# Attention sums that stay transposed and come back through DRAM as channel rows

## The chip, the cores and the metric

One core of one Trainium2 chip. Times are device microseconds of the whole program, one launch; the figure to predict is the median of the runs.

## The reference

A macaron block on x of 8 x 1024 x 256 (8192 rows), float32:

```python
x = x + 0.5 * ffn(layernorm(x))
x = x + attn(layernorm(x))
x = x + 0.5 * ffn(layernorm(x))
```

`ffn` is itself an attention over small groups and a mixture of 8 experts; the change doesn't touch it. `attn` has 16 heads of 16 channels over 8 sequences of 1024 positions:

```python
qkv = x @ W_attn.T + b_attn
att = q @ k.T / sqrt(16) + rel_bias          # by distance, 32 buckets
att = softmax(where(causal, att, -inf))
y = (att @ v) @ W_proj.T + b_proj
```

## The kernel before, in words

The program is a row of stages, with a barrier of all engines between two of them: constants, the first ffn, the projections to q, k and v (`attention_qkv`), attention (`attention_core`), the output projection (`attention_out`), the second ffn. The change concerns attention and the output projection.

Attention runs over 32 units: one sequence and four heads each. For unit n three things go on at once. **Scores of the next unit**: PE multiplies 32 query blocks by keys (`scores`, L2006) into one of two PSUM pairs, and DVE adds the bias and takes the minimum per query over the keys (L2297); the scores are negated, so this is the softmax's maximum. The 32 steps fall into two halves: the first four query blocks of the four heads, and the last four. After each half DVE transposes its 16 minima per partition (L2305), POOL splits them in four operations into three bf16 parts (`parts`, L2354 to L2361), and SP stores these to DRAM in four small DMAs (L1958), waits until they have landed, and loads them back as three more rows under the queries (L1962). This is `rows(n + 1, half)`. **Probabilities of this unit**: PE multiplies keys by queries again, with those three rows, into 36 tiles of up to 512 columns (`tile`, L2023); ACT seeds the tiles near the diagonal with the bias (L2203) and takes exp (L2212). Tiles 0 to 9 are half 0, and tile 10 is the first of half 1: it waits for the load of `rows(n, 1)`. **Sums**: PE multiplies values by probabilities in ten groups (`weigh_v`, L2045) into a bank that has, for each head, 32 rows: 16 channels, the sum of the probabilities in row 16, and nothing. ACT copies the bank to SBUF once per half (`copy_o`, L2219). Then PE turns it back to position rows with four transposes (`turn_back`, L2056) into a score bank, and DVE takes the reciprocal of the sums (L2310) and multiplies (L2312) into `vall`. The table `SEQ` places the two turns in the order of the 32 score steps, and `free` finds for each user of a score bank which earlier user must have left it.

The order on every engine is written out by hand, and so is SP's queue: for unit n the 22 loads of queries, keys and bias of unit n + 2 (L1588, L1594, L1600), `rows(n + 1, 0)`, four bias loads that wait for DVE's last half (`near`, L1605), and `rows(n + 1, 1)`.

The projection takes 16 groups of 512 positions: POOL copies the heads of a group side by side (L2414), PE transposes (L2430), ACT and DVE copy out of PSUM (L2456, L2474), PE multiplies with the weights (L2446), DVE adds bias and residual rows that SP has loaded (L2404), and ACT stores them (L2464).

Of the kernel before, what the change touches and what calls it, by code (L numbers as in the profile page):

```python
# [76 lines left out]
class Phase(ExitStack):  # L77
# [7 lines left out]
    def sb(self, name, shape, dt=F32):  # L85
        return self.enter_context(self.core.nc.sbuf_tensor(f"{self.name}_{name}", shape, dt))
# [1480 lines left out]
class Ahead:  # L1567


    def __init__(self, core, ph, qd, kd, neard, neardT):  # L1570
        self.core, self.qd, self.kd, self.neard, self.neardT = core, qd, kd, neard, neardT
        self.qst = ph.sb("qst", [KROWS, 3, 2, HG, T // 2], BF16)
        self.kst = ph.sb("kst", [KROWS, 3, HG, T], BF16)
        self.bias = ph.sb("bias", [P, HG, T])
        self.biasT = ph.sb("biasT", [P, 3, HG, 2 * P])
        self.vb = ph.sb("vb", [P, 3, QB, HG, 32])

        def sem(name):
            return core.ctx.enter_context(core.nc.semaphore("ahead_" + name))
# [24 lines left out]
    def load_near(self, queue, n, hh):  # L1604
        queue.dma_start(self.bias[:, hh, T - 2 * P:T], self.neard[bass.ds(n % NHG * HG + hh, 1), :, P:3 * P].rearrange(  # L1605
            "h p k -> p (h k)")).then_inc(self.s_near[hh], 16)

# [269 lines left out]
def attention_core(core, pre, lowd, vall):  # L1877
# [15 lines left out]
    def step(s):  # L1893
# [3 lines left out]
    TURN_BEFORE = {30: 0, 11: 1}  # L1897
    SEQ = [x for s in range(STEPS + 1) for x in
           ([("turn", TURN_BEFORE[s])] if s in TURN_BEFORE else []) + ([("step", s)] if s < STEPS else [])]
    ROUND = len(SEQ)  # L1900

    with Phase(core, "attn") as ph:
        qst, kst, bias, biasT, vb = pre.qst, pre.kst, pre.bias, pre.biasT, pre.vb
        s_load, s_bT, s_near, s_vz, s_one, s_bz = pre.s_load, pre.s_bT, pre.s_near, pre.s_vz, pre.s_one, pre.s_bz
        probT = ph.sb("probT", [P, 2, HG, 512])
        oT = ph.sb("oT", [P, HW])
        low = ph.sb("low", [P, 2, 32])
        lowT = ph.sb("lowT", [P, 2, 32])
        lowr = ph.sb("lowr", [P, 2, 32])
        lowp = ph.sb("lowp", [P, 2, 3, 32], BF16)  # L1910
        rinv = ph.sb("rinv", [P, 2, HALF, HG])
        s_part = [ph.sem("part0"), ph.sem("part1")]
        s_lowd = [ph.sem("lowd0"), ph.sem("lowd1")]
        s_row = [ph.sem("row0"), ph.sem("row1")]
        s_fin = [ph.sem("fin0"), ph.sem("fin1")]
        (s_vb, s_lz, s_S, s_low, s_lowT, s_chain, s_ST, s_exp, s_PV, s_Osb, s_Y, s_rinv,
         s_marked, s_seed) = (
            ph.sem(x) for x in ("vb", "lz", "S", "low", "lowT", "chain", "ST", "exp", "PV", "Osb",
                                "Y", "rinv", "marked", "seed"))
        LOADS = 16 * 3 * len(Q_PARTS)  # L1920
        score = [core.ps[:, 0:2, :].rearrange("p a b -> p (a b)"), core.ps[:, 2:4, :].rearrange("p a b -> p (a b)")]
        tbank = [core.ps[:, 4 + i, :] for i in range(3)]
        obank = core.ps[:, 7, :]

        def after(n, u):

            return n + 1, (u + 1) % 3

        def before(n, u):

            return n - 1, (u + 2) % 3

        def last(n):
            return isinstance(n, int) and n == NU - 1

        block = ph.block()

        @block.sync
        def _(sp):
            def load(n, u):  # L1940
                if not under(n, 3):
                    sp.wait_ge(s_ST, NT * (n - 2))
                pre.load_queries(sp, n, u)
                pre.load_keys(sp, n, u)
                pre.load_biasT(sp, n, u)

            def near(n):

                for hh in range(HG):
                    if not under(n, 1):  # L1950
                        sp.wait_ge(s_low, STEPS * (n - 1) + STEPS // 2 + (hh + 1) * HALF)
                    pre.load_near(sp, n, hh)

            def rows(n, u, half):

                sp.wait_ge(s_part[half], n + 1)
                for quad in range(4):
                    sp.dma_start(lowd[bass.ds(n * 2 + half, 1), :, :].rearrange(  # L1958
                        "o s (c q r) -> o q c s r", q=4, r=32)[:, quad, :, :, :].rearrange("o c s r -> (o c) s r"),
                        lowp[quad * 32:quad * 32 + HALF * HG, half, :, :]).then_inc(s_lowd[half], 16)  # L1960
                sp.wait_ge(s_lowd[half], 64 * n + 64)
                sp.dma_start(qst[K6:KROWS, u, half, :, :].rearrange("s h t -> s (h t)"),  # L1962
                             lowd[bass.ds(n * 2 + half, 1), :, :].rearrange("o s t -> (o s) t")
                             ).then_inc(s_row[half], 16)

            rows(0, 0, 0)
            near(1)
            rows(0, 0, 1)

            def body(n, u):  # L1970
# [8 lines left out]
            thirds(NU, body)  # L1979

        @block.tensor
        def _(pe):
            def free(n, k):

                for m, at in [(n, x) for x in range(k - 2, -1, -2)] + [(n - 1, x) for x in range(ROUND - 2 + k % 2, -1, -2)]:
                    if isinstance(m, int) and m < 0:
                        pe.wait_ge(s_low, STEPS - 1 + k % 2)
                        return
                    kind, x = SEQ[at]
                    if kind == "step" and not last(m):  # L1990
                        pe.wait_ge(s_low, STEPS * (m + 1) + x + 1)
                        return
                    if kind == "turn" and not (x == 1 and under(m, 1)):
                        pe.wait_ge(s_fin[x], m + 1 - x)
                        return

            def scores(n, u, s, k, now=None):
                if now is not None:
                    free(now, k)
                half, hh, ii = step(s)  # L2000
                if s == 0:
                    pe.wait_ge(s_load[u], (n - u) * (LOADS // 3) + LOADS)
                w = (half * HALF + ii + 1) * P
                for a in range(0, w, 512):
                    e = min(w, a + 512)
                    mm = nc.tensor.matmul(score[k % 2][:, a:e], qst[0:K6, u, half, hh, ii * P:(ii + 1) * P],  # L2006
                                          kst[0:K6, u, hh, a:e], start=True, stop=True)
                mm.then_inc(s_S, 1)

            def tile(n, u, t):  # L2010
                _, _, half, near, pieces = TILE[t]
                if t == 0:
                    pe.wait_ge(s_row[0], 16 * n + 16)
                if t == FIRST[HALF1]:
                    pe.wait_ge(s_row[1], 16 * n + 16)
                if near:
                    pe.wait_ge(s_seed, SEEDED[NT] * n + SEEDED[t + 1])
                elif not (under(n, 1) and t < 3):
                    pe.wait_ge(s_exp, NT * n + t - 2)
                at = 0  # L2020
                for k, (hh, j, qb, nb) in enumerate(pieces):
                    x = (qb - half * HALF) * P
                    mm = nc.tensor.matmul(tbank[t % 3][:, at:at + nb * P], kst[:, u, hh, j * P:(j + 1) * P],  # L2023
                                          qst[:, u, half, hh, x:x + nb * P], start=(k == 0 and not near), stop=False,
                                          skip_group_check=True)
                    at += nb * P
                mm.then_inc(s_ST, 1)

            def weigh_v(n, u, g):
                pe.wait_ge(s_exp, NT * n + FIRST[g + 1])  # L2030
                half = GROUPS[g][0][0]
                if g == 0:
                    pe.wait_ge(s_vb, n + 1)
                if g == HALF1 or g == 0 and not under(n, 1):
                    pe.wait_ge(s_Osb, 2 * n + half)
# [529 lines left out]
```

## Time and profile before

| | us |
|---|---|
| median of 3 runs | 2480.76 (2478.89 to 2487.64) |
| span of the profiled execution | 2478.3 |
| first ffn, constants and q, k, v | 0 to 861 |
| attention | 861 to 1830 |
| output projection | 1830 to 1903 |
| second ffn | 1903 to 2478 |

| engine | busy, share of the span |
|---|---|
| PE | 2203.6 us, 89% |
| DVE | 1930.9 us, 78% |
| ACT | 1570.7 us, 63% |
| POOL | 911.8 us, 37% |

The page gives no time outside the span, which lies 0.6 us below the fastest run and 2.5 below the median; the profiled execution's own time is taken as those 2.5 us more than its span. The shares over the whole span are averages of stages with different limits; they say nothing about attention, where POOL rests and PE, DVE and ACT are all nearly full.

### The profile page before, as it was taken

The numbers are of one execution on the slowest core, as the hardware profiler recorded it, in microseconds if no ns is written. First come the engines' busy times: TensorE is split into PE (matmuls) and PEld (weight loads), VectorE is DVE, ScalarE is ACT, GpSimd is POOL, SyncE is SP. The second block draws the span as 40 slices with busy tenths as digits, with TensorE's granted clock in tenths as the row PEclk, the third lists the DMA queues.
The fourth block names the chain that finished last, engine by engine and source line by source line (L and its number), as shares of the span: only waits on it lengthen the run. The fifth ranks groups of instructions, "written<-read, shape, count | busy, mean of one in ns | idle before, by whom it ended". The sixth has DMA issues, their size and how long they took to land. (4 is left out here: it accounts for less than half of the span.)

```text
span 2478.3 us, 47227 instructions
## 1 busy us (share of the span) xinstructions
PE 2203.6 (89%) x15156; PEld 1303.2 (53%) x15156; DVE 1930.9 (78%) x5492; ACT 1570.7 (63%) x3207; POOL 911.8 (37%) x1158
## 2 busy tenths in 40 slices
PE   6999997977489899999999999999987999999473
PEld 4666665865255434444444444444456566666363
DVE  4777776489498789989889889989836577777496
ACT  2555553266244459999999999999951455554264
POOL 1587786036354400000000000000011377787266
PEclk8999998999699979999999999999998999999797
DMA  4233353866277425554444445544236023232773
GB/s 121 77 128 112 103 196 107 276 198 187 85 207 204 143 60 93 99 97 90 94 88 90 89 94 98 95 97 89 53 104 211 18 86 103 94 108 68 227 230 103
DMA packets 233752, 298.78 MB, mean 121 GB/s; under 512 B 43150, under 2 KB 181457, under 8 KB 232867
## 3 DMA queue, kind: packets, MB, share of 16 engines
q1 hardware_dynamic: 206483, 235.82, 37.5%
q0 software_dynamic: 17152, 50.49, 5.4%
q10 hardware_dynamic: 9872, 9.45, 1.2%
q8 instruction: 124, 2.03, 0.4%
q14 instruction: 121, 0.99, 0.1%
HBM read 203.36 MB, written 100.60 MB: 123 GB/s over the span
## 5 line engine op out<-in xcount | busy, mean ns | idle before, releaser
L2297 DVE CUSTOM_DVE_ANT_0 banks<-banks,ahead_bias 128x128 f32<-128x128 f32 (+7 forms) x1024 | 760.7, 777 | 93.3 <-PE banks L2006 80.1
L2212 ACT ACTIVATE attn_probT<-banks 128x512 f32<-128x512 f32 x1152 | 623.1, 608 | 71.6 <-PE banks L2023 61.1
L2006 PE MATMUL banks<-ahead_kst,ahead_qst 96*128 96x512 bf16 (+3 forms) x1536 | 425.9, 337 | 12.0 <-DVE attn_low L2297 7.2
L2023 PE MATMUL banks<-ahead_qst,ahead_kst 99*128 99x256 bf16 (+3 forms) x2176 | 394.7, 280 | 6.7 <-ACT banks L2203 1.3
L2354 POOL CAST attn_lowp<-attn_lowT 128x32 bf16<-128x32 f32 x64 | 13.4, 209 | 847.4 <-DVE attn_lowT L2305 847.4
L2045 PE MATMUL banks<-attn_probT,ahead_vb 128*32 128x256 f32 (+3 forms) x4352 | 315.5, 400 | 8.6 <-ACT attn_probT L2212 8.0
L2203 ACT COPY banks<-ahead_biasT 128x512 f32<-128x512 f32 x480 | 281.2, 611 | 16.8 <-PE banks L2061 7.1
L2006 PEld LDWEIGHTS banks<-ahead_kst,ahead_qst 96*128 96x128 bf16 x1536 | 118.9, 97 | 264.8 <-DVE attn_low L2297 175.1
L2023 PEld LDWEIGHTS banks<-ahead_qst,ahead_kst 99*128 99x128 bf16 x2176 | 180.5, 97 | 140.1 <-ACT attn_probT L2212 43.2
L441 PE MATMUL banks<-ffn_xT,winT 128*128 128x512 f32 x512 | 247.9, 607 | 4.6 <-DVE ffn_w L758 1.7
L983 POOL TENSOR_TENSOR ffn_w1T<-ffn_ring,own 128x512 f32<-128x512 f32 x128 | 134.4, 1063 | 160.8 <-PE banks L478 91.6
L1395 PE MATMUL banks<-ffn_w,ffn_xT 128*128 x576 | 146.5, 412 | 48.0 <-ACT banks L1242 47.6
L2045 PEld LDWEIGHTS banks<-attn_probT,ahead_vb 128*32 128x32 f32 x4352 | 107.5, 109 | 139.7 <-ACT attn_probT L2212 71.8
L1395 PEld LDWEIGHTS banks<-ffn_w,ffn_xT 128*128 128x128 f32 x576 | 115.8, 206 | 72.5 <-issue 55.5
L623 ACT ACTIVATE ffn_w<-banks,ffn_qk_b 128x512 f32<-128x512 f32 x64 | 44.0, 687 | 170.4 <-PE banks L441 170.4
L2297 DVE DVE_READ_ACCUMULATOR2_ANT attn_low<- 128x1 f32 x1024 | 145.0, 142 | 0.0
L973 POOL DMA_INDIRECT disp<-ffn_ring,ffn_slot x128 | 127.8, 998 | 39.2 <-issue 30.5
L752 DVE COPY ffn_ring<-banks 128x512 f32<-128x512 f32 x128 | 87.2, 681 | 55.9 <-PE banks L478 55.6
L441 PEld LDWEIGHTS banks<-ffn_xT,winT 128*128 128x128 f32 x512 | 91.2, 193 | 74.1 <-issue 63.1
L498 PE MATMUL banks<-woutT,ffn_w1T 128*128 128x264 f32 x512 | 127.7, 394 | 2.2 <-ACT banks L605 2.1
L453 PE MATMUL banks<-winT,ffn_xT 128*128 128x264 f32 x512 | 128.0, 393 | 1.0 <-DVE ffn_ring L775 1.0
L1201 POOL DMA_INDIRECT x<-ffn_ring,ffn_inv x72 | 77.4, 1075 | 127.8 <-DVE ffn_inv L1497 93.3
(262 smaller groups left out, 3910.5 us busy)
## 6 DMA issues: line engine op xcount, KB each, us to landing
ffn_ring<-disp SPq DMA_DIRECT2D x144, 257.0 KB, 3.2
ahead_qst<-qparts SPq DMA_DIRECT2D x384, 64.0 KB, 2.9
ahead_kst<-kparts SPq DMA_DIRECT2D x192, 128.0 KB, 5.2
ffn_ring<-in_L_attn_x_dram SPq DMA_DIRECT2D x32, 512.0 KB, 4.7
ffn_w<-in_L_ffn_w_dram SPq DMA_DIRECT2D x16, 1024.0 KB, 9.3
ahead_bias<-neard SPq DMA_DIRECT2D x128, 128.0 KB, 2.1
ahead_biasT<-neardT SPq DMA_DIRECT2D x128, 128.0 KB, 5.7
ffn_ring<-x SPq DMA_DIRECT2D x32, 512.0 KB, 4.7
```

Source lines behind the costliest of these rows:

```text
L441: mm = nc.tensor.matmul(bank[QK], core.winT[:, k, j * P:(j + 1) * P], xT[:, u, k, :], start=(k == 0), stop=(k == KB - 1))
L453: mm = nc.tensor.matmul(bank[VA + t % 2][:, 0:CN], xT[:, u, k, t * P:(t + 1) * P], core.winT[:, k, 2 * C:3 * C + NE], start=(k == 0), stop ...
L498: mm = nc.tensor.matmul(bank[VA + t % 2][:, 0:CN], oT[:, k, t * P:(t + 1) * P], core.woutT[:, k, :], start=False, stop=(k == KB - 1), skip ...
L973: pool.indirect_dma_start(disp, bass.IndirectOffsetOnAxis(ap=slot[:, i:i + 1], axis=0), rb[:, n % 3, t, :], None).then_inc(s_disp[n % 3], 16)
L983: nc.gpsimd.tensor_tensor(prob[:, t % 2, :, :].rearrange("p (b j) (l i) -> p b (j l) i", b=2, i=16), over(mine, 16, 3), wide_own, ALU.mult ...
L1395: mm = nc.tensor.matmul(part, xT[:, u, k, t * P:(t + 1) * P], w12[:, k, bass.ds(e * C, C)], start=False, stop=(k == KB - 1), skip_group_ch ...
L2006: mm = nc.tensor.matmul(score[k % 2][:, a:e], qst[0:K6, u, half, hh, ii * P:(ii + 1) * P], kst[0:K6, u, hh, a:e], start=True, stop=True)
L2023: mm = nc.tensor.matmul(tbank[t % 3][:, at:at + nb * P], kst[:, u, hh, j * P:(j + 1) * P], qst[:, u, half, hh, x:x + nb * P], start=(k == ...
L2045: mm = nc.tensor.matmul(obank[32 * hh:32 * hh + 32, x:x + nb * P], vb[:, u, j, hh, :], probT[:, g % 2, i, at:at + nb * P], start=hh not in ...
L2203: nc.scalar.copy(tbank[t % 3].rearrange("p (a c) -> p a c", a=4 if len(pieces) == HG else 2), near).then_inc(s_seed, 1)
L2212: nc.scalar.activation(probT[:, g % 2, i, 0:w], tbank[t % 3][:, 0:w], ACT.Exp, scale=-1.0).then_inc(s_exp, 1)
L2297: nc.vector.tensor_tensor_reduce(out=part, in0=part, in1=bias[:, hh, T - w:T], scale=1.0, scalar=BIG, op0=ALU.add, op1=ALU.min, accum_out= ...
```

## The change

ACT's copy of the sums now goes into one of two halves of `back.oT`, and nothing is turned back. SP stores it to DRAM (`od`). When a unit's two halves have landed, SP loads the 16 channel rows of its four heads into 64 partitions of what was `vall` (`yT`: one column per position, one partition per channel) and the four rows of probability sums, as 128x32, into `sums`. POOL raises them to the power -1, SP stores them (`invd`) and loads them back so that each head's row stands in 16 partitions (`spread`), and POOL multiplies. The steps are spread over three units: unit n's sums are loaded and inverted in the body of unit n + 1, and multiplied in that of n + 2. The projection then has its transposed operand already. The last two units' steps run at the start of the projection, which keeps eight buffers of residual rows in place of four.

```diff
+class Back:
...
+    def load(self, queue, n):
+        for half in range(2):
+            queue.wait_ge(self.s_ost[half], 16 * n + 16)
+        rows, cols = self.place(n)
+        heads = self.od[n, :, :].rearrange("(h r) t -> h r t", r=32)
+        queue.dma_start(self.yT[rows, cols], heads[:, 0:AD, :]).then_inc(self.s_raw[n % 2], 16)
+        if n:
+            queue.wait_ge(self.s_inv, n)
+        queue.dma_start(self.sums[:, :], heads[:, AD, :]).then_inc(self.s_sums, 16)
+
+    def store_inverse(self, queue, n):
+        queue.wait_ge(self.s_inv, n + 1)
+        queue.dma_start(self.invd[n, :, :], self.sums[:, :]).then_inc(self.s_invd, 16)
+
+    def load_spread(self, queue, n):
+        queue.wait_ge(self.s_invd, 16 * n + 16)
+        if n:
+            queue.wait_ge(self.s_norm, n)
+        queue.dma_start(self.spread[self.place(n)[0], :],
+                        over(self.invd[n, :, :], AD, 1)).then_inc(self.s_spread, 16)
+
+    def invert(self, pool, n):
+        pool.wait_ge(self.s_sums, 16 * n + 16)
+        if n:
+            pool.wait_ge(self.s_invd, 16 * n)
+        self.core.nc.gpsimd.tensor_tensor(self.sums[:, :], self.sums[:, :], self.minus[:, :], ALU.pow).then_inc(self.s_inv, 1)
+
+    def normalise(self, pool, n):
+        pool.wait_ge(self.s_spread, 16 * n + 16)
+        pool.wait_ge(self.s_raw[n % 2], 16 * (n // 2) + 16)
+        rows, cols = self.place(n)
+        self.core.nc.gpsimd.tensor_tensor(self.yT[rows, cols], self.yT[rows, cols], self.spread[rows, :],
+                                          ALU.mult).then_inc(self.s_norm, 1)
...
-                if not (isinstance(n, int) and n + 2 >= NU):
-                    load(n + 2, (u + 2) % 3)
-                if not last(n):
-                    rows(*after(n, u), 0)
-                if not (isinstance(n, int) and n + 2 >= NU):
-                    near(n + 2)
-                if not last(n):
-                    rows(*after(n, u), 1)
+            if prev:
+                back.store(sp, n - 1, 1)
+            if nxt2:
+                load(n + 2, (u + 2) % 3)
+            if nxt:
+                rows(*after(n, u), 0)
+            if prev:
+                sp.wait_ge(s_vb, n + 1)
+                back.load(sp, n - 1)
+            back.store(sp, n, 0)
+            if nxt2:
+                near(n + 2, range(HG - 1))
+            if prev:
+                back.store_inverse(sp, n - 1)
+            if nxt2:
+                near(n + 2, (HG - 1,))
+            if nxt:
+                rows(*after(n, u), 1)
+            if prev:
+                back.load_spread(sp, n - 1)
...
-            def turn_back(n, half, k, now=None):
...
-            def finish(n, half, k):
...
-                    values(*after(n, u))
-                    parts(n + 1, 0)
-                    parts(n + 1, 1)
+                values(*after(n, u))
+            if n >= 2:
+                pool.wait_ge(s_vb, min(n + 2, NU))
+                back.normalise(pool, n - 2)
+                pool.wait_ge(back.s_norm, n - 1)
+            if not last(n):
+                parts(n + 1, 0)
+            if n >= 1:
+                back.invert(pool, n - 1)
+                pool.wait_ge(back.s_inv, n)
+            if not last(n):
+                parts(n + 1, 1)
...
+    for n in range(NG):
+        b, first = n // 2, n % 2 * GT * P
+        pe.wait_ge(back.s_norm, NHG * (b + 1))
...
```

In SP's queue, attention, one unit before (`lowd` and `ahead_qst<-lowd` are the two DMAs of `rows`, `ahead_bias` is `near`):

```order
L1958 DMA lowd<-attn_lowp 16x3x32 x4
L1962 DMA ahead_qst<-lowd 3x2048
L1588 DMA ahead_qst<-qparts 16x4x512 x12
L1594 DMA ahead_kst<-kparts 16x4x1024 x6
L1600 DMA ahead_biasT<-neardT 128x256 x4
L1958 DMA lowd<-attn_lowp 16x3x32 x4
L1962 DMA ahead_qst<-lowd 3x2048
L1605 DMA ahead_bias<-neard 128x256 x4
```

and one unit of the change, after the same two DMAs of the second `rows` (`od` is the store of sums, `attention_vall<-od` the channel load, `proj_sums<-od` the load of sums, `invd` the store of the inverse, `proj_spread` its load):

```order
L1654 DMA proj_spread<-invd 64x1x1024
L1634 DMA od<-proj_oT 128x512
L1588 DMA ahead_qst<-qparts 16x4x512 x12
L1594 DMA ahead_kst<-kparts 16x4x1024 x6
L1600 DMA ahead_biasT<-neardT 128x256 x4
L2010 DMA lowd<-attn_lowp 16x3x32 x4
L2014 DMA ahead_qst<-lowd 3x2048
L1641 DMA attention_vall<-od 64x1x1024
L1644 DMA proj_sums<-od 128x1x32
L1634 DMA od<-proj_oT 128x512
L1605 DMA ahead_bias<-neard 128x256 x3
L1648 DMA invd<-proj_sums 128x32
```

Behind these come the fourth `ahead_bias` load and the next second `rows`. So six more DMAs stand between one unit's second `rows` and the next one's, and the store of the inverse, which waits for POOL, stands ahead of it.

In POOL's order, one unit before (from the second split to the next first one):

```order
L2354 CAST attn_lowp<-attn_lowT 128x32
L2356 TENSOR_TENSOR attn_lowr<-attn_lowT,attn_lowp 128x32
L2359 CAST attn_lowp<-attn_lowr 128x32
L2361 TENSOR_TENSOR attn_lowp<-attn_lowr,attn_lowp 128x32
L2345 COPY ahead_vb<-attention_vall 128x32x16
L2354 CAST attn_lowp<-attn_lowT 128x32
```

and of the change, from the inversion (`proj_sums`) on:

```order
L1661 TENSOR_TENSOR proj_sums<-proj_sums,proj_minus 128x32
L2374 CAST attn_lowp<-attn_lowT 128x32
L2376 TENSOR_TENSOR attn_lowr<-attn_lowT,attn_lowp 128x32
L2379 CAST attn_lowp<-attn_lowr 128x32
L2381 TENSOR_TENSOR attn_lowp<-attn_lowr,attn_lowp 128x32
L2365 COPY ahead_vb<-attention_vall 128x32x16
L1667 TENSOR_TENSOR attention_vall<-attention_vall,proj_spread 64x1024
L2374 CAST attn_lowp<-attn_lowT 128x32
```

The inversion stands ahead of the second split, and the multiplication ahead of the first.

## Rows read from the trace of the kernel before

**Rows 1.** Busy us by stage: PE, PEld, DVE, ACT, POOL (instructions); clock, DMA share, GB/s.

```profile
890.00:1820.00 930.00, 908.77 (x8190) 403.38 (x8188) 814.35 (x2170) 873.60 (x1680) 74.24 (x283) 1.00 0.46 88
1830.00:1903.00 73.00, 71.07 (x384) 63.44 (x384) 55.35 (x64) 9.38 (x16) 16.58 (x16) 0.98 0.69 224
```

**Rows 2.** Table of waits, attention 890 to 1815 us: total us, times, longest.

```profile
ACT attn_probT L2212 <- PE banks L2023: 36.8, 66, 1.0
...
ACT attn_probT L2212 <- PE banks L2045: 9.6, 31, 0.3
```

**Rows 3.** Timeline of SP's queue: start us, us, line, transfer, count.

```profile
101.87 0.59 SPq L387 DMA_DIRECT2D neard<-relrow  x1
...
1302.64 1.73 SPq L1958 DMA_DIRECT2D lowd<-attn_lowp  x4
...
1305.72 6.80 SPq L1588 DMA_DIRECT2D ahead_qst<-qparts  x12
...
1317.28 1.83 SPq L1958 DMA_DIRECT2D lowd<-attn_lowp  x4
...
1323.49 7.33 SPq L1605 DMA_DIRECT2D ahead_bias<-neard  x4
...
1331.94 0.32 SPq L1958 DMA_DIRECT2D lowd<-attn_lowp  x1
```

**Rows 4.** SP's own waits, attention 890 to 1815 us.

```profile
SPq L1605 <- DVE attn_low L2297: 175.1, 68, 5.2
...
SPq L1958 <- POOL attn_lowp L2361: 57.5, 33, 15.6
```

**Rows 5.** Timeline of POOL in one unit.

```profile
1301.48 0.21 POOL L2354 CAST attn_lowp<-attn_lowT 128x32 bf16<-128x32 f32 x1 [17.50 <-DVE attn_lowT L2305]
...
1330.79 0.21 POOL L2354 CAST attn_lowp<-attn_lowT 128x32 bf16<-128x32 f32 x1 [17.50 <-DVE attn_lowT L2305]
```

**Rows 6.** Timelines of PE, ACT, DVE: turns, tile 10, ACT's gaps, last turn.

```profile
1307.15 0.66 PE L2056 MATMUL banks<-ident,attn_oT 128*128 128x128 f32 x4
...
1309.06 0.60 PE L2023 MATMUL banks<-ahead_qst,ahead_kst 99*128 99x128 bf16 x5
...
1309.19 2.55 ACT L2212 ACTIVATE attn_probT<-banks 128x512 f32<-128x512 f32 x5 [0.34 <-PE banks L2023]
...
1328.73 0.60 ACT L2212 ACTIVATE attn_probT<-banks 128x512 f32<-128x512 f32 x1 [0.31 <-PE banks L2045]
...
1829.50 0.42 DVE L2312 TENSOR_TENSOR attention_vall<-banks,attn_rinv 128x256 f32<-128x256 f32 x1
```

**Rows 7.** Timeline of PE and its weight loads in the projection.

```profile
1834.69 3.62 PE L2446 MATMUL banks<-wprojT,proj_yT 128*128 128x256 f32 x16
...
1843.24 3.32 PEld L2446 LDWEIGHTS banks<-wprojT,proj_yT 128*128 128x128 f32 x16
...
1843.35 3.62 PE L2446 MATMUL banks<-wprojT,proj_yT 128*128 128x256 f32 x16
...
1847.68 3.62 PE L2446 MATMUL banks<-wprojT,proj_yT 128*128 128x256 f32 x16
```

**Rows 8.** Busy us by window while a table copy runs alone; columns as above.

```profile
200.00:202.00 2.00, 2.00 (x15) 1.35 (x16) 1.83 (x9) 2.00 (x6) 1.84 (x4) 1.00 0.26 91
```

**Rows 9.** Table of DMA issues: KB each, median us from issue to landing.

```profile
ahead_bias<-neard SPq DMA_DIRECT2D x128, 128.0 KB, 2.1
...
const_embT<-in_L_attn_rel_emb_dram SPq DMA_DIRECT2D x1, 2.0 KB, 2.6
```

**Rows 10.** Groups of instructions, POOL: busy us, mean ns.

```profile
L953 POOL TENSOR_TENSOR ffn_ring<-ffn_ring,row_ln_g 128x1024 f32<-128x1024 f32 x30 | 65.4, 2180 | 3.2 <-ACT ffn_ring L579 3.2
...
L934 POOL TENSOR_TENSOR ffn_ring<-ffn_ring,mhalf 128x4 f32<-128x4 f32 x32 | 33.2, 1038 | 2.7
...
L2356 POOL TENSOR_TENSOR attn_lowr<-attn_lowT,attn_lowp 128x32 f32<-128x32 f32 x64 | 15.6, 244 | 5.2
...
L936 POOL TENSOR_TENSOR ffn_ring<-ffn_ring 128x4 f32<-128x4 f32 x32 | 6.5, 204 | 2.5
```

More of the change, by code:

```diff
@@ L2382, in attention_out @@
-def attention_out(core, x, vall, out):
+    qst, kst, bias, biasT, vb = pre.qst, pre.kst, pre.bias, pre.biasT, pre.vb
+    s_load, s_bT, s_near, s_vz, s_one, s_bz = pre.s_load, pre.s_bT, pre.s_near, pre.s_vz, pre.s_one, pre.s_bz
+    probT = ph.sb("probT", [P, 2, HG, 512])
+    low = ph.sb("low", [P, 2, 32])
+    lowT = ph.sb("lowT", [P, 2, 32])
+    lowr = ph.sb("lowr", [P, 2, 32])
+    lowp = ph.sb("lowp", [P, 2, 3, 32], BF16)
+    s_part = [ph.sem("part0"), ph.sem("part1")]
+    s_lowd = [ph.sem("lowd0"), ph.sem("lowd1")]
@@ new lines, in attention_core, with after @@
+    s_row = [ph.sem("row0"), ph.sem("row1")]
+    (s_vb, s_lz, s_S, s_low, s_lowT, s_chain, s_ST, s_exp, s_PV, s_marked, s_seed) = (
+        ph.sem(x) for x in ("vb", "lz", "S", "low", "lowT", "chain", "ST", "exp", "PV", "marked", "seed"))
+    s_Osb = back.s_Osb
+    LOADS = 16 * 3 * len(Q_PARTS)
+    score = [core.ps[:, 0:2, :].rearrange("p a b -> p (a b)"), core.ps[:, 2:4, :].rearrange("p a b -> p (a b)")]
+    tbank = [core.ps[:, 4 + i, :] for i in range(3)]
+    obank = core.ps[:, 7, :]
+    def after(n, u):
+        return n + 1, (u + 1) % 3
@@ new lines, in _, with minimum, turn_low, body @@
+    @block.vector
+    def _(dve):
+        def minimum(n, s):
+            half, hh, ii = step(s)
+            i = half * HALF + ii
+            if s < HALF * HG and ii == 0:
+                dve.wait_ge(s_near[hh], 16 * n + 16)
+            wait_apart(dve, s_S, STEPS * n + s + 1)
+            w = (i + 1) * P
+            part = score[s % 2][:, 0:w]
+            c = hh * HALF + ii
+            nc.vector.tensor_tensor_reduce(out=part, in0=part, in1=bias[:, hh, T - w:T], scale=1.0,
+                                           scalar=BIG, op0=ALU.add, op1=ALU.min,
+                                           accum_out=low[:, half, c:c + 1]).then_inc(s_low, 1)
+        def turn_low(n, half):
+            dve.wait_ge(s_low, STEPS * n + STEPS // 2 * (half + 1))
+            if not under(n, 1):
+                dve.wait_ge(s_part[half], n)
+            nc.vector.transpose(lowT[:, half, :], low[:, half, :]).then_inc(s_lowT, 1)
+        nc.vector.memset(low[:, :, :], 0.0).then_inc(s_lz, 1)
+        dve.wait_ge(s_bz, HG)
+        dve.wait_ge(s_lz, 1)
+        for s in range(STEPS):
+            minimum(0, s)
+            if s == STEPS // 2 - 1:
+                turn_low(0, 0)
+        turn_low(0, 1)
+        def body(n, u):
+            if not last(n):
+                for s in range(STEPS):
+                    minimum(n + 1, s)
+                    if s == STEPS // 2 - 1:
+                        turn_low(n + 1, 0)
+                turn_low(n + 1, 1)
+        thirds(NU, body)
@@ new lines, in attention_out, with _, load @@
+    xr = ph.sb("xr", [P, XR, GT, C])
+    s_load = [ph.sem(f"load{i}") for i in range(XR)]
+    s_store = [ph.sem(f"store{i}") for i in range(XR)]
+    s_xb, s_ops, s_osb = (ph.sem(x) for x in ("xb", "ops", "osb"))
+    bank = [core.ps[:, i, :] for i in range(8)]
+    block = ph.block()
+    @block.sync
+    def _(sp):
+        def load(n):
+            v, turns = n % XR, n // XR
+            if turns:
+                sp.wait_ge(s_store[v], 16 * turns)
+            sp.dma_start(xr[:, v, :, :], rows[n, :, :, :]).then_inc(s_load[v], 16)
+        for n in range(XR // 2):
+            load(n)
+        back.load(sp, NU - 1)
+        for n in range(XR // 2, XR):
+            load(n)
+        back.store_inverse(sp, NU - 1)
+        back.load_spread(sp, NU - 1)
+        for n in range(XR, NG):
+            load(n)
```

941 lines of the change are left out of this document (408 added, 533 removed).

## Prediction

> **What bounds the kernel now.** I read five views, from coarse to fine. The busy time by stage comes first [rows 1]: the attention stage runs from about 861 to 1830 us, the projection from 1830 to 1903 us, and they are the two stages that the change touches. In the attention stage PE, ACT and DVE are all near full (909, 874 and 814 of 930 us), POOL does almost nothing (74 us) and the DMA engines are half used (0.46). The table of waits [rows 2] says what an attention unit could gain at all: ACT, with no long stall, idles only 36.8 + 9.6 us, that is 46.4 / 31.6 units = 1.5 us of a 29.3 us unit. So even a perfect removal of the turn-back work is worth at most some 45 us. The queue of SP is the third view [rows 3]: one unit of DMA issues, in program order. Its own waits [rows 4] say how much of it is slack. POOL's timeline [rows 5] gives the period: the same cast starts at 1301.48 and at 1330.79 us, 29.31 us apart. What the reader is to see is that one loop closes through these queues. SP's second half of the minima (four small stores, a wait, a load, from 1302.64 us) feeds tile 10 of the unit, at 1309.06 us on PE [rows 6]; tile 10 and what follows give DVE its last minimum, POOL splits the minima in four operations from 1330.79, and SP begins again at 1331.94.
>
> **What the change takes away.** Eight transposes a unit on PE and a reciprocal and a product on DVE for each half go. PE's four take 0.66 us each time [rows 6], and the ACT waits that lie behind the two sets are those of 0.34 and 0.31 us [rows 6]: 0.65 us a unit, 20 us over the stage, if nothing else takes their place. ACT's copy stays. At the end of the stage the last turn, which ends with DVE's product at 1829.92 [rows 6], is replaced by one DMA issue: 1 us.
>
> In the projection, POOL's copies, PE's transposes and both PSUM copies go. A group now takes 4.33 us on PE (1843.35 to 1847.68), of which 16 matmul records at the pace of their weight loads, 3.32 us and the step to the next one, are 3.4 [rows 7]. 16 x 0.9 = 14 us, and the first matmul need not wait for copy, transposes and evacuation (1834.69 [rows 7], in a stage that starts at 1830): 4 us. DVE's 55.35 us of the stage lose 16 of 64 operations [rows 1], so it stays under 55. DMA is the cover that could run out: 0.69 of 73 us [rows 1] is 50 us of transfers for a stage that would last 55. So 18 us at best, 8 if the transfers pace it; I take **17 us**, as 50 is still below 55.
>
> **What the change adds, and where.** Per unit SP issues six more DMAs: two stores of 256 KB, the channel load of 256 KB, the sums (16 KB), the inverse, the spread (256 KB). The order rows show where: between the two halves of the minima, in the loop above. And POOL's inversion now stands ahead of the second split on POOL, and the inverse's store ahead of the second half of the minima on SP. So whoever waits for the sums holds back tile 10 of the next unit. SP's slack is 175.1 + 57.5 us in 31 units [rows 4], 7.5 us a unit, of which POOL's four operations (1.15) are no slack. I therefore sum the loop as it must run if SP never waits for compute:
>
> - second half of the minima, 1302.64 to 1305.72: 3.08 [rows 3]
> - spread issue 0.59, as for the table copy with the same kind of four-row source; store issue 0.43, a quarter of the 1.73 us that four small stores take (both [rows 3]): 1.02
> - 22 loads of the unit after next, 1305.72 to 1317.28: 11.56 [rows 3]
> - first half of the minima, whose stores land behind those loads, 1317.28 to 1323.49: 6.21 [rows 3]
> - from the channel load's issue to the sums' landing: 5.45 (below)
> - the inversion: p (below)
> - POOL's four operations to SP's next start, 1330.79 to 1331.94: 1.15 [rows 3, 5]
>
> Together **28.5 us + p** against 29.31 now. The store of half 0 and three bias loads are issued while SP waits for the sums; the inverse's store and the fourth bias load (0.7 us) lie beside POOL's four operations.
>
> The landing: a 128 KB load that all queues share lands 2.1 us after its issue [rows 9]; of that about 0.35 is data, at four times the 91 GB/s below, so 1.75 is fixed. The channel load's source has four heads as its outer dimension. The table copy with a four-row source runs alone at 91 GB/s with 0.26 of the DMA engines [rows 8], so 256 KB take 2.85 us. The sums go behind it in 128 short runs; the only such row, a transposed load of 2 KB in many short runs, lands after 2.6, 0.85 over the fixed part [rows 9]. 1.75 + 2.85 + 0.85 = 5.45. The other end is a load on all engines and sums that don't queue behind it: 0.65 of issue + 2.6 = 3.25. I take 5.45, since the source has the four-row form of the slow row. On this the Trainium skill speaks against the change ("DMA: Bandwidth & Descriptors", "Why a DMA increments its semaphore by 16 and not by 1"): a DMA uses the largest number of engines up to 16 that divides the slowest dimension of both sides, which is four here. The trace agrees, with 0.26 of the engines busy. With all engines the loop would be 2.2 us shorter and the time 66 us lower.
>
> The inversion p: POOL raises 128x32 values to a power. The trace has powers on 128x4 only: 1.038 us, against 0.204 for a plain product of the same shape; a plain 128x32 takes 0.244 [rows 10]. If what the power adds (0.834) is per element, 0.209 each, p = 0.244 + 32 x 0.209 = **6.92 us**. If it is a fixed cost, p = 1.08. These are the two ends. I take the upper: a plain operation grows by 0.04 us from 4 to 32 elements, so the 0.834 is the arithmetic of the power itself, and nothing in the rows shows a fixed cost of that size on POOL. The Trainium skill ("GPSIMD Engine Reference", "Instruction dispatch") says that such an instruction is an ordinary loop over elements in the core's own code, which speaks for the upper end; no run so far shows it for a power.
>
> POOL's product of 64x1024 is taken at the 2.18 us of 128x1024 [rows 10]; it stands ahead of the first split, which SP reaches five microseconds later, so it hides. If that cover went it would add up to 2.2 us to the first half of the minima. The stores and the spread take DMA time in the first part of the unit, where the share is low; nothing waits for them inside a unit but ACT's next copy, a unit later. In the projection the last unit's inversion is needed only by group 14, 48 us in.
>
> **The sum.** Loop 28.5 + 6.92 = 35.4 us, 6.1 above 29.31. It closes for units 1 to 30: 30 x 6.1 = +183 us. Less 17 in the projection and 1 at the end of attention: +165. The removed turns give nothing, since ACT now waits for SP. The span of the profiled execution is 2478.3 us; the median of the runs, 2480.8, lies 2.5 above it. 2480.8 + 165 = **2646 us**. This case's own range: the loop's terms to within 1.2 us each way, 2600 to 2680.
>
> **Rivals.**
> *The power has a fixed cost.* Against: the rows above. For: nothing was measured at 32. Then p = 1.08, the loop 29.6, 0.3 over today's, +8 us in attention, -18: 2471; with the same 1.2 us on the loop, and the compute bound below, 2435 to 2500.
> *The sums come early and the compute bound returns (the faster side).* If the channel load spreads over all engines, or the sums pass it, and p is small, the loop is 26.3 + 1.1 = 27.4 us. It decides from the point where loop and p together fall below the compute period: p + landing under 5.6 us. Then ACT's 0.65 us a unit is won: 2480.8 - 20 - 18 = 2443, 2425 to 2455. For it: the load's write side has 64 partitions. Against: the four-row copy.
> *The power's cost grows, but less than in proportion* (p of 2.5 to 5.5), or grows in full while the sums come early (33.2 - 29.3 = 3.9 us a unit): 2500 to 2595.
>
> **Chances.** Full loop 0.56, partial 0.15, fixed cost 0.19, early sums 0.10. A difference under 0.5% (12 us) is about what a measurement of this kernel can't tell from none; faster than 2468 is all of the early sums and 0.10 of the fixed cost, together 0.20; within, 0.07 of the fixed cost; slower, the rest, 0.73. The range takes in the full loop, the partial case and all but the lowest part of the other two: 2440 to 2675.
>
> **What would show it.** In the profile after: POOL's power on 128x32 near 6.9 us (near 1.1 and the forecast is wrong); POOL's cast 35 us apart from unit to unit; PE idle at tile 10 for several microseconds with SP's small load of the minima as its releaser; SP waiting on POOL for the inverse; projection near 56 us. It is wrong if the unit stays below 30 us, or if the sums land in 3 us.

## The result, and the profile after

| | us |
|---|---|
| median of 4 runs before | 2484.18 (2478.89 to 2487.64) |
| median of 4 runs after | 2784.07 (2778.07 to 2788.64) |
| ratio after / before | 1.1209, 95% interval 1.1186 to 1.1233 |
| span of the profiled execution after | 2776.3 |
| attention before, after | 969 (861 to 1830), 1280.7 (861 to 2141.7) |
| output projection before, after | 76.4, 63.7 |

The change makes the kernel 300 us slower; the forecast was 165 us slower, and the time lies above its range. The stages say where: attention is 311.7 us longer and the projection, from SP's first load of it to SP's first load of the second ffn, is 12.7 us shorter; together +299. (Before, these two loads were issued at 1830.19 and 1906.55 us.)

The busy time by stage, of the attention units and of the projection; the columns are those of [rows 1].

```profile
890.00:2120.00 1230.00, 960.01 (x7863) 410.80 (x7860) 782.85 (x2044) 885.68 (x1655) 305.28 (x340) 0.85 0.54 93
2141.70:2205.40 63.70, 55.97 (x256) 48.39 (x256) 40.33 (x48) 0.00 (x0) 10.11 (x3) 1.00 0.88 279
```

ACT was busy for 94% of the stretch of [rows 1] and is for 72% of this one, DVE for 64% where it had 88%. So the stage isn't full of work any more: something makes everybody wait.

The waits of the attention stage, from the tables of SP, POOL, DVE and ACT (us in total, times, longest):

```profile
SPq L1648 <- POOL proj_sums L1661: 284.8, 30, 10.4
SPq L2014 <- DMA lowd<-attn_lowp: 257.8, 63, 9.3
...
SPq L1605 <- DVE attn_low L2332: 9.4, 11, 5.0
...
POOL proj_sums L1661 <- DMA proj_sums<-od: 519.3, 30, 19.2
...
DVE banks L2332 <- DMA ahead_bias<-neard: 212.8, 29, 10.5
...
ACT attn_probT L2247 <- PE banks L2075: 304.7, 194, 6.4
```

In [rows 4] SP waited 175.1 us for DVE. That is 9.4 now: SP waits for the inverse, for its own small stores to land, and hardly for the compute engines. POOL in turn waits for the sums. This is the closed loop of the forecast. The third wait to notice is new and was in no step of it: DVE stands 7.3 us before the first bias load of 29 units.

One turn of the loop, SP's queue (start us, us, line, transfer, count), answers to [rows 3]:

```profile
1401.45 0.32 SPq L1648 DMA_DIRECT2D invd<-proj_sums  x1
1401.82 0.43 SPq L1605 DMA_DIRECT2D ahead_bias<-neard  x1
1402.66 2.47 SPq L2010 DMA_DIRECT2D lowd<-attn_lowp  x4
...
1406.50 0.54 SPq L1654 DMA_DIRECT2D proj_spread<-invd  x1
1407.08 0.47 SPq L1634 DMA_DIRECT2D od<-proj_oT  x1
1407.59 5.59 SPq L1588 DMA_DIRECT2D ahead_qst<-qparts  x12
...
1418.06 1.73 SPq L2010 DMA_DIRECT2D lowd<-attn_lowp  x4
1427.10 0.25 SPq L2014 DMA_DIRECT2D ahead_qst<-lowd  x1
1427.46 0.53 SPq L1641 DMA_DIRECT2D attention_vall<-od  x1
1428.04 0.51 SPq L1644 DMA_DIRECT2D proj_sums<-od  x1
1428.60 0.48 SPq L1634 DMA_DIRECT2D od<-proj_oT  x1
1429.12 1.81 SPq L1605 DMA_DIRECT2D ahead_bias<-neard  x3
1440.31 0.32 SPq L1648 DMA_DIRECT2D invd<-proj_sums  x1
```

and POOL's timeline of the same turn, which answers to [rows 5]:

```profile
1401.49 0.21 POOL L2374 CAST attn_lowp<-attn_lowT 128x32 bf16<-128x32 f32 x1
...
1414.47 2.36 POOL L1667 TENSOR_TENSOR attention_vall<-attention_vall,proj_spread 64x1024 f32<-64x1024 f32 x1 [11.29 <-issue]
...
1434.86 5.43 POOL L1661 TENSOR_TENSOR proj_sums<-proj_sums,proj_minus 128x32 f32<-128x32 f32 x1 [16.83 <-DMA proj_sums<-od]
1440.35 0.21 POOL L2374 CAST attn_lowp<-attn_lowT 128x32 bf16<-128x32 f32 x1
```

The terms of the forecast's sum can be read off as differences: 1402.66 to 1406.50 is the second half of the minima, 1407.59 to 1418.06 the 22 loads, 1418.06 to 1427.46 the first half, 1427.46 to 1434.86 the landing of the sums, and to 1440.31 the inversion and the issue of its store. This turn is one of the shorter ones, 38.86 us from cast to cast; the 28 turns in which SP still loads a later unit lie between 38.0 and 43.2. The table below has the means over 26 of them (27 for the turn itself), for this kernel and for the experiments, each from the same events on SP and POOL.

The table of DMA issues, attention of after (KB each, median us from issue to landing); [rows 9] had 2.1 for the bias loads of the whole run:

```profile
ahead_bias<-neard SPq DMA_DIRECT2D x120, 128.0 KB, 6.2
attention_vall<-od SPq DMA_DIRECT2D x31, 256.0 KB
```

### The profile page after: what moved, and what is told of

Its sections match the earlier page's. It is cut to its first block and busy times, and to the rows that moved or that the text cites. A ratio compares the mean times of both kernels' runs of the same rounds, so it can differ in the third digit from the quotient of the medians.

```text
span 2776.3 us, 46608 instructions
## 1 busy us (share of the span) xinstructions
PE 2249.3 (81%) x14770; PEld 1298.6 (47%) x14772; DVE 1883.6 (68%) x5348; ACT 1586.4 (57%) x3191; POOL 1145.2 (41%) x1207
## 5 line engine op out<-in xcount | busy, mean ns | idle before, releaser
L2247 ACT ACTIVATE attn_probT<-banks 128x512 f32<-128x512 f32 x1152 | 633.5, 603 | 333.4 <-PE banks L2075 329.3
L2058 PE MATMUL banks<-ahead_kst,ahead_qst 96*128 96x512 bf16 (+3 forms) x1536 | 465.0, 366 | 184.2 <-DVE attn_low L2332 182.5
L2075 PE MATMUL banks<-ahead_qst,ahead_kst 99*128 99x256 bf16 (+3 forms) x2176 | 438.2, 303 | 87.6 <-DMA ahead_qst<-lowd 82.1
L1661 POOL TENSOR_TENSOR proj_sums<-proj_sums,proj_minus 128x32 f32<-128x32 f32 x32 | 173.6, 5426 | 532.7 <-DMA proj_sums<-od 519.3
L2097 PE MATMUL banks<-attn_probT,ahead_vb 128*32 128x256 f32 (+3 forms) x4352 | 348.1, 434 | 7.2 <-ACT attn_probT L2247 4.0
L2058 PEld LDWEIGHTS banks<-ahead_kst,ahead_qst 96*128 96x128 bf16 x1536 | 130.0, 104 | 440.3 <-DVE attn_low L2332 344.7
L2075 PEld LDWEIGHTS banks<-ahead_qst,ahead_kst 99*128 99x128 bf16 x2176 | 197.2, 104 | 245.7 <-DMA ahead_qst<-lowd 89.9
L1667 POOL TENSOR_TENSOR attention_vall<-attention_vall,proj_spread 64x1024 f32<-64x1024 f32 x32 | 75.5, 2361 | 376.6 <-issue 355.6
L2097 PEld LDWEIGHTS banks<-attn_probT,ahead_vb 128*32 128x32 f32 x4352 | 114.1, 116 | 171.6 <-issue 76.6
```

Source lines behind the costliest of these rows:

```text
L1661: self.core.nc.gpsimd.tensor_tensor(self.sums[:, :], self.sums[:, :], self.minus[:, :], ALU.pow).then_inc(self.s_inv, 1)
L2058: mm = nc.tensor.matmul(score[s % 2][:, a:e], qst[0:K6, u, half, hh, ii * P:(ii + 1) * P], kst[0:K6, u, hh, a:e], start=True, stop=True)
L2097: mm = nc.tensor.matmul(obank[32 * hh:32 * hh + 32, x:x + nb * P], vb[:, u, j, hh, :], probT[:, g % 2, i, at:at + nb * P], start=hh not in ...
L2247: nc.scalar.activation(probT[:, g % 2, i, 0:w], tbank[t % 3][:, 0:w], ACT.Exp, scale=-1.0).then_inc(s_exp, 1)
```

## The experiments

All are the changed kernel with one thing altered, except where two are named. The mean terms, in us a unit:

| term | forecast | change | E1 | E2 | E3 | E4 | E7 | E8 |
|---|---|---|---|---|---|---|---|---|
| second half of the minima | 3.08 | 3.83 | 3.13 | 3.63 | 3.83 | 3.91 | 3.13 | 3.69 |
| spread and store, issue | 1.02 | 1.09 | 1.09 | 1.28 | 1.12 | 1.26 | 1.10 | 1.09 |
| 22 loads | 11.56 | 11.64 | 12.14 | 10.78 | 11.81 | 10.86 | 12.17 | 12.01 |
| first half of the minima | 6.21 | 9.68 | 8.85 | 6.80 | 9.09 | 6.88 | 8.93 | 8.94 |
| issue to landing of the sums | 5.45 | 7.44 | 7.50 | 7.53 | 3.83 | 3.80 | 2.19 | 6.33 |
| inversion | 6.92 | 5.45 | 0.28 | 5.45 | 5.45 | 5.45 | 5.45 | 5.45 |
| POOL's split, to SP's next start | 1.15 | 1.20 | 1.20 | 1.32 | 1.35 | 1.32 | 1.20 | 1.20 |
| sum | 35.39 | 40.33 | 34.19 | 36.79 | 36.48 | 33.48 | 34.17 | 38.71 |
| turn of the loop, from POOL | | 40.39 | 34.20 | 36.81 | 36.53 | 33.50 | 34.22 | 38.74 |

The seven terms lie end to end, so they add up to the turn by construction. That next to no wait for another engine hides in the change's terms is shown by its table of waits: of SP's waits for compute engines, 284.8 us are for the inversion and 44.7, most of it, for POOL's split, which are terms of their own; DVE has 9.4 and PE 5.3 us in some 30 units. (In E7 the sums are issued 0.58 us ahead of the channel load, and the terms are counted from there.)

**E1, no inversion.**

```diff
-  ... self.sums[:, :], self.minus[:, :], ALU.pow)
+  ... self.sums[:, :], self.minus[:, :], ALU.mult)
```

> The change with the power replaced by a plain product of the same two operands: the inversion is left out, so the sums are not reciprocals; everything else stays. Loop theory (the unit is as long as SP's chain of DMAs, with the inversion in it): the inversion goes from 5.43 us to about 0.25, the unit from 38.9 to 33.7, 30 x 5.2 = 155 us less than the change: near 2629. Rival (the lower granted clock, 0.85 instead of 1.00, and DVE's 7 us waits for bias loads make the unit long, the inversion lies beside them): under 1 us a unit, 2755 to 2784.

Measured 2610.7 us, ratio to before 1.0502 (1.0478 to 1.0526): 173 us less than the change. The loop theory holds, the clock and DVE's waits are not the bound: taking 5.17 us from POOL took 6.2 from the unit, where the rival allowed under 1. Both halves of the minima shrank along with it, by 0.83 and 0.70 us, and the 22 loads grew by 0.50.

**E2, the spread on all engines.** The source's repeats become its outer dimension.

```diff
-                        over(self.invd[n, :, :], AD, 1) ...
+                        over(self.invd[n, :, :], AD, 0) ...
```

> The change with the spread load's source written with the 16 repeats as its outer dimension and the four heads inside, so that it can go to all DMA engines; the channels then get the sums of other heads, which leaves the result wrong and the work the same. Theory (a load on a quarter of the engines fills their queues, and the small stores of the minima wait behind it): the first half of the minima goes from 9.4 us back towards the 6.2 of before, 30 x 3 = 90 us less: near 2695. Rival (the total of the bytes does it, DMA share 0.56 against 0.46): no change beyond 0.5%, 2770 to 2798.

Measured 2689.9, 1.0838 (1.0820 to 1.0856): 94 us less. SP's queue in E2:

```profile
1418.19 1.83 SPq L2010 DMA_DIRECT2D lowd<-attn_lowp  x4
1424.08 0.25 SPq L2014 DMA_DIRECT2D ahead_qst<-lowd  x1
1424.44 0.54 SPq L1641 DMA_DIRECT2D attention_vall<-od  x1
```

From the first of the four 3 KB stores to the next issue behind their load it takes 6.25 us here against 9.40 in the rows above, though nothing between the spread and them was changed. The bytes are the same in both kernels; the order of the spread's dimensions is what differs. The spread itself comes sooner too: POOL's product, which waits for it, starts 3.69 us after the spread's issue (mean), 8.85 in the change.

**E3, the channel load and the sums on all engines.**

```diff
-        queue.dma_start(self.yT[rows, cols], heads[:, 0:AD, :]) ...
+        queue.dma_start(self.yT[rows, cols], heads[:, 0:AD, :].rearrange("h r t -> r h t")) ...
-        queue.dma_start(self.sums[:, :], heads[:, AD, :]) ...
+        queue.dma_start(self.sums[:, :], heads[:, AD, :].rearrange("h (c k) -> c h k", k=HG * T // P)) ...
-        queue.dma_start(self.invd[n, :, :], self.sums[:, :]) ...
+        queue.dma_start(self.invd[n, :, :].rearrange("h (c k) -> c h k", k=HG * T // P), self.sums[:, :]) ...
```

> The change with the channel load in channel-major order and the sums in chunk-major order, so that both have 16 or more rows in their outer dimension; the spread load is as in the change. The channels then meet the sums of other heads, so the result is wrong and the work the same. Theory (queues of a quarter of the engines): the sums land 4 us after the channel load's issue instead of 7.4, the second half of the minima takes 3.1 instead of 3.84, DVE's wait for the bias loads shrinks from 7 us: 30 x 4 = 120 us less, near 2665. Rival (total of the bytes): no change beyond 0.5%, 2770 to 2798.

Measured 2672.6, 1.0753 (1.0713 to 1.0792): 112 us less. The sums land 3.83 us after the channel load's issue. The table of DMA issues of E3:

```profile
ahead_bias<-neard SPq DMA_DIRECT2D x108, 128.0 KB, 2.8
attention_vall<-od SPq DMA_DIRECT2D x28, 256.0 KB, 3.6
```

The bias loads, which queue behind the channel load, land in 2.8 us where they took 6.2 (and 6.3 in E2, which left the channel load as it was). Not as expected: the second half of the minima stayed at 3.83.

**E4, both.** E2 and E3 together; POOL permutes the columns of W_proj once, with the constants.

```diff
...
+            nc.gpsimd.tensor_copy(wperm[:, :, :].rearrange("p m (e d h) -> p (m e) d h", h=HG, d=AD),
+                                  wraw[:, 14:16, :].rearrange("p m (e h d) -> p (m e) d h", h=HG, d=AD))
...
```

> Both loads and the sums on all engines; yT is channel-major inside a unit and the columns of W_proj are permuted to it once, by one POOL copy in the constants' stage. Theory: 3 + 4 us a unit less, 30 x 7 = 210, near 2575; the loop is then 31.9 us a unit, still over the 29.3 of the kernel before. Rival (total of the bytes): 2770 to 2798. If one of the two loads alone does it, this run equals that one.

Measured 2586.6, 1.0419 (1.0402 to 1.0437): 198 us less, near the 94 + 112 of the two alone. DVE's wait for the bias loads falls from 212.8 to 13.0 us, as the table of waits of E4 shows:

```profile
DVE banks L2340 <- DMA ahead_bias<-neard: 13.0, 12, 3.5
```

**E5, the inversion one unit later**, with the transfers of the change. SP stores the inverse behind the 22 loads and issues the spread behind the first half; POOL splits both halves first.

```diff
+            if n >= 2:
+                back.store_inverse(sp, n - 2)
             if nxt:
                 rows(*after(n, u), 0)
+            if n >= 2:
+                back.load_spread(sp, n - 2)
             if prev:
...
                 back.load(sp, n - 1)
             back.store(sp, n, 0)
             if nxt2:
-                near(n + 2, range(HG - 1))
-            if prev:
-                back.store_inverse(sp, n - 1)
-            if nxt2:
-                near(n + 2, (HG - 1,))
+                near(n + 2, range(HG))
             if nxt:
                 rows(*after(n, u), 1)
-            if prev:
-                back.load_spread(sp, n - 1)
...
+                parts(n + 1, 0)
+                parts(n + 1, 1)
...
             if n >= 2:
...
                 back.normalise(pool, n - 2)
...
-            if not last(n):
-                parts(n + 1, 0)
             if n >= 1:
                 back.invert(pool, n - 1)
...
-            if not last(n):
-                parts(n + 1, 1)
...
```

> The change with the inversion one unit later: POOL splits both halves of the minima first, then multiplies and inverts; SP stores the inverse of unit n - 2 behind the 22 loads and loads the spread behind the first half of the minima. Same DMAs, same loads on a quarter of the engines. Loop theory: the sums' landing (7.44 us) and the inversion (5.45) leave SP's chain; what stays is 9.68 + 1.09 + 11.64 + 3.83 + 1.20, and 4.3 of issues that used to lie in the wait, 31.7 us a unit against 40.4: 28 x 8.7 = 244 less, near 2540. Rival (DVE's wait of 7.0 us for the bias loads that queue behind the channel load is a bound of its own: 25.8 busy + 3.5 of other waits + 7.0 = 36.3): near 2670. Rival (the bytes and the clock): over 2750.

Measured 2555.8, 1.0292 (1.0275 to 1.0310): 228 us less, with a mean unit of 32.4 us. The order alone is worth more than any single repair of the transfers.

**E6, E5 and E4 together.**

> The inversion one unit later, and both loads and the sums on all engines, with the columns of W_proj permuted once. Loop theory: SP's chain is 6.88 + 1.26 + 10.86 + 3.91 + 1.20 + 4.3 = 28.4 us, under the 28.7 that the unit would take with ACT's two waits behind the turns gone: the loop no longer binds, 20 us less in attention and 13 in the projection than the kernel before: near 2451. Rival (more DMA traffic and POOL's work beside PE keep the unit at 30 to 31 us): 2500 to 2530.

Measured 2460.9, 0.9908 (0.9890 to 0.9925): 22 us or 0.9% under the kernel before, which its interval tells from none, and 10 us over the expected value. Busy time by stretch in E6, attention and projection:

```profile
890.00:1820.00 930.00, 884.02 (x7984) 378.30 (x7982) 778.50 (x2053) 878.87 (x1688) 315.47 (x344) 0.99 0.58 124
1825.60:1885.40 59.80, 54.88 (x255) 47.97 (x253) 41.17 (x48) 0.00 (x0) 11.39 (x3) 1.00 0.88 296
```

ACT is as full as in [rows 1], with more bytes moved (124 GB/s against 88) and PE's clock at 0.99. POOL waits for DVE again, as in [rows 5]; its two long instructions of the change lie in the gap:

```profile
1418.01 0.21 POOL L2380 CAST attn_lowp<-attn_lowT 128x32 bf16<-128x32 f32 x1 [17.21 <-DVE attn_lowT L2346]
...
1419.22 2.36 POOL L1675 TENSOR_TENSOR attention_vall<-attention_vall,proj_spread 64x1024 f32<-64x1024 f32 x1
1421.66 5.43 POOL L1669 TENSOR_TENSOR proj_sums<-proj_sums,proj_minus 128x32 f32<-128x32 f32 x1
```

The unit takes 29.0 us against 29.31. That is 0.3 us a unit, not the 0.65 expected of the turns' removal. The projection starts 4.6 us earlier than in the kernel before (SP's first load of it at 1830.19 there) and takes 59.9 us instead of 76.4; this is SP's queue in E6:

```profile
1825.58 2.23 SPq L2438 DMA_DIRECT2D proj_xr<-x  x4
...
1885.44 1.76 SPq L388 DMA_DIRECT2D ffn_ring<-x  x4
```

So most of the 22 us come from the projection.

**E7, the sums ahead of the channel load.** Two lines of `load` change places.

> The change with the load of the sums issued ahead of the channel load instead of behind it; nothing else moves. Theory (the sums wait in the queues behind the 256 KB on a quarter of the engines): they land about 3 us after the issue instead of 7.44, 28 x 4.4 = 123 us less, near 2661; DVE's wait for the bias loads stays. Rival (the sums' short runs are slow in themselves): landing stays near 7, 2770 to 2798.

Measured 2611.5, 1.0510 (1.0487 to 1.0533): 173 us less, 50 more than expected. SP's and POOL's timelines of E7:

```profile
1424.68 0.54 SPq L1643 DMA_DIRECT2D proj_sums<-od  x1
1425.26 0.51 SPq L1644 DMA_DIRECT2D attention_vall<-od  x1
```

```profile
1426.87 5.43 POOL L1661 TENSOR_TENSOR proj_sums<-proj_sums,proj_minus 128x32 f32<-128x32 f32 x1 [13.62 <-DMA proj_sums<-od]
```

The power starts 2.19 us after the sums' issue; in the change it starts 7.44 us after the channel load's issue, 6.86 after the sums' own. So the sums' 128 short runs cost little by themselves; some 4.7 us of their landing was the channel load ahead of them, and 0.58 its issue. Both halves of the minima shrank by some 0.7 us each, as in E1.

**E8, the channel load and the sums without company.**

```diff
                 back.load(sp, n - 1)
+                sp.wait_ge(back.s_sums, 16 * n)
             back.store(sp, n, 0)
```

> The change with one more wait on SP: the store of half 0 and the first three bias loads are issued only when the sums have landed, so the channel load and the sums travel without the 640 KB that the change issues behind them. SP issues them beside the inversion, so the wait itself costs the chain nothing. Theory (transfers issued behind the channel load share its four engines and slow it): the sums land after 5.45 us, the forecast's value, instead of 7.44; 28 x 2.0 = 56 less, near 2728. Rival (256 KB on a quarter of the engines take that long by themselves): landing stays near 7.4, and the time within 0.5% of 2784, or above it if the later bias loads hold DVE longer than now.

Measured 2737.6, 1.1053 (1.1015 to 1.1091): 46 us less. The landing goes to 6.33, between the two expectations. Of the 1.99 us by which the forecast's term was short, 1.11 were the transfers issued behind the two loads, and 0.88 are in the two loads themselves. Busy time by window in E8, where the channel load (issued at 1414.60) and the sums are all that moves; last two columns DMA share and GB/s:

```profile
1416.00:1417.00 1.00, 1.00 (x18) 0.51 (x10) 0.67 (x3) 0.97 (x2) 0.00 (x0) 1.00 0.15 33
1417.00:1418.00 1.00, 0.07 (x1) 0.00 (x0) 0.00 (x0) 0.97 (x3) 0.00 (x0) 1.00 0.22 90
1418.00:1419.00 1.00, 0.00 (x0) 0.00 (x0) 0.00 (x0) 0.76 (x2) 0.00 (x0) 1.00 0.26 90
```

The pace is the 91 GB/s at 0.26 of the engines that the forecast took from the table copy [rows 8]. The window ahead of it runs at 33 GB/s; that the missing 0.88 us lie there is what the rows suggest, and no run tested it. DVE waits longer for its bias loads here than in the change (235.7 us against 212.8), and the kernel is faster all the same: that wait was a consequence of the loop and not a second bound.

**E9, two powers of 128x16 in place of one of 128x32.**

> The change with the inversion as two powers of 128x16, one after the other, in place of one of 128x32. If the power's cost is 0.157 us an element and 0.41 fixed, as the durations 1.04 (128x4) and 5.43 (128x32) give by a straight line, each takes 2.9 us: 5.84 together, and 28 x 0.45 = 13 us more than the change, near 2797. If the cost went in steps or by a larger fixed part, each would lie away from 2.9.

One run, 2789.5 us, 5 above the change; a single run can't tell 5 from 13 us. The durations of the powers answer the question. The instructions of one line in E9 (ns min/median/max):

```profile
L1663 POOL TENSOR_TENSOR proj_sums<-proj_sums,proj_minus x32: 2898/2899/2912, 953.4 to 2165.5; 128x16 f32<-128x16 f32 x32
```

1.04, 2.90 and 5.43 us for 4, 16 and 32 values a partition lie within 0.03 us of a straight line: 0.157 us a value and 0.41 fixed. (The power of 4 values has the exponent -0.5, the other two -1; these two alone give 0.158 and 0.37.)

## Why the forecast was right in kind and wrong in size

**The bound** was named rightly. The loop through SP's queue and POOL's inversion sets the unit, SP waits for hardly anything else, and each experiment that shortens one of its terms shortens the unit by at least that much (3.6 us for 2.9 in E2, 6.2 for 5.2 in E1). What other terms give on top of it, 0.2 to 1.0 us, stays open. One of the signs was not seen as told: PE's longest waits are not at tile 10 (81.5 us in 47 waits for the load of the minima) but at the scores, behind DVE's wait for its bias loads (175.7 us in 30).

**The step that failed** is the pricing of DMAs that share engines with a transfer on a quarter of them. It failed at two terms.

- *"first half of the minima, whose stores land behind those loads, 1317.28 to 1323.49: 6.21"* was carried over from before, with the sentence that the stores and the spread take DMA time where the share is low and nothing waits for them inside a unit. It is 9.68. The first half's stores do wait: the spread has a four-row source, the 22 loads that follow land later behind it (the four `ahead_biasT` loads after 8.5 us, 5.9 in E2), and the small stores land behind all of it. E2 and E4 bring the term to 6.80 and 6.88 with the same bytes, so 2.8 to 2.9 of the 3.5 us go with the spread's four-row form (2.2, if E3 is taken as E4's base). E1, E3, E7 and E8 leave the spread alone and still bring the term to between 8.9 and 9.1; why is open.
- *"1.75 + 2.85 + 0.85 = 5.45"* for the sums' landing is 7.44. The pace behind the 2.85 was right (90 GB/s in E8). What was left out is the 640 KB that SP issues right behind (1.11 us, E8). The 0.85 for short runs is not borne out: issued first, the sums need 2.19 us in all, 0.44 over the 1.75 taken as fixed (E7).

The second half of the minima is 0.75 longer than taken as well. It shrinks to 3.13 in E1 and E7, and not in E2 to E4 or E8; its cause stays open.

The Trainium skill ("DMA: Bandwidth & Descriptors", "Queues, rings and completion order") says that each DMA engine takes up the descriptors of its ring in order, and ("Why a DMA increments its semaphore by 16 and not by 1") that a DMA which SP issues and which is split over fewer than 16 engines goes to the lowest-numbered ones. By that, the spread, the channel load and the sums with their four-row sources all sit on the same four engines, and a later DMA on all 16 is done only when its parts behind them are done. The landings agree (bias loads 6.2 us behind the channel load, 2.8 with 16 rows outermost in it); which engine carried what is shown by no row here. Of a channel load and sums on all engines the forecast had said that the loop would be 2.2 us shorter and the time 66 us lower: E3 does that, and it is 3.9 us and 112.

**The power.** 5.43 lies between the two ends, 1.08 and 6.92. It grows with the number of values, as argued. The size was off because all of the 0.834 us by which a power of 128x4 exceeds a plain product were put on its four values, 0.209 each; by the line of E9 a value costs 0.157 and the rest is fixed. This miss went the other way, 1.47 us a unit, and hid a part of the others. Net, the terms were short by 40.33 - 35.39 = 4.94 us, which over 28 units is 138 us. That 2784 - 2646 is 138 too is in part chance: two turns counted too many (12 us) went the other way, and the projection (4 us), the ends of the stage (2 to 3) and the profiled run, which lies 6 us below the median, about made that up.

**The count.** 30 turns were taken. 28 run at full length; the last three, with no loads of a later unit left, take 29.2, 22.7 and 24.8 us. 28 x (40.39 - 29.31) = 310 of the stage's 311.7.

**The projection** gave 12.7 us, not 17. E6 gives 16.5 (76.4 to 59.9) with the same projection. In the change DVE stands still for 6.25 us before a row load that SP issued at 2168.20, behind the wait for the last inverse and the spread:

```profile
2177.43 1.23 DVE L2480 TENSOR_TENSOR proj_xr<-proj_xr,row_proj 128x1024 f32<-128x1024 f32 x1 [6.25 <-DMA proj_xr<-x]
```

PE's 55 us were right: its matmuls take 54.88 of the stage's 59.8 us in E6, and no engine is fuller there.

**The rivals.** The fixed-cost power is out: 5.43 us in the change, where it had 1.08, and E9's line. Early sums with the power's cost grown in full were one of the partial cases, at a loop of 33.2 us; E3, which makes only the sums early, runs at 36.5, as the spread still costs; E4, which mends both, at 33.5. The faster side, 2443, is approached only by E6 at 2461, with both loads mended and the work in another order: the inversion is no shorter there, it just isn't waited for.

**The clock** fell to 0.85 in the attention stage, from 1.00 [rows 1]. Busy time by window of after, in the turn shown above (the third figure from the end is PE's clock):

```profile
1429.00:1430.00 1.00, 0.50 (x5) 0.20 (x2) 0.00 (x0) 0.76 (x2) 0.00 (x0) 1.00 0.48 162
...
1433.00:1434.00 1.00, 0.00 (x0) 0.00 (x0) 0.00 (x0) 0.00 (x0) 0.00 (x0) 0.50 0.27 48
```

PE has nothing to do between 1429.5 and 1436.05, where DVE waits for its bias load, and the granted clock goes to 0.50, the lower level of 1.2 GHz. In E6, where PE waits little, it is 0.99. So it reads as a consequence of the waits: SP's chain waits for PE only 5.3 us in the whole stretch, so PE's pace has next to no part in its terms. No run varied the clock by itself.

## What to carry over

A new round trip through DRAM is priced by who queues behind it: on the queue that issues it, and on each DMA engine that it occupies for longer than the others. A transfer whose outer dimension is four deserves a second look at the order of its dimensions: the same bytes with 16 outside left the small stores behind them at 6.9 us in place of 9.7. And when a result is needed only much later, a step put between two steps of a loop should first be moved behind both: that alone gave 228 of the 300 us back.

## What the runs showed of the hardware

- A 16 KB load issued behind a 256 KB load with a four-row source (0.26 of the engines busy) lands 6.9 us after its own issue, ahead of it after 2.2; 128 KB loads behind it land after 6.2 us, and after 2.8 when the 256 KB have 16 rows outermost.
- POOL's power on 128 partitions: 1.04 us for 4 values each, 2.90 for 16, 5.43 for 32. POOL's plain product of 64x1024 takes 2.36 us here, no less than 128x1024 (2.18, [rows 10], in another stage): half the partitions saved nothing.
- A load with a four-row source paces at 90 GB/s into SBUF (E8), as the table copy did from DRAM to DRAM (91, [rows 8]).
